# Loading the next batch's keys and queries on an earlier event in a self-attention stage

## The diff under test

The wait on `valued` (all values matmuls of the previous batch) ahead of the load of keys and queries becomes a wait on `scored` (all column scores of the previous batch). The wait on `valued` now stands behind that load, ahead of the loads of values and context. The transfers, their order and the arithmetic stay as they were.

```diff
@@ -644,8 +644,9 @@
                 def batch(b, s, half, first, last):
                     if not first and not last:
+                        sp.wait_ge(scored, SU * b)
+                        load_self_operands(sp, scr, stacks, b + 1, 1 - s)
                         sp.wait_ge(valued, SU * b)
-                        load_self_operands(sp, scr, stacks, b + 1, 1 - s)
                         load_values(b + 1, 1 - s)
                         context.load(sp, io, b + 1, 1 - s)
                     if not first:
```

## What the kernel has to compute

```python
q, k = rope(proj(WQ_w, WQ_b)), rope(proj(WK_w, WK_b))
v = proj(WV_w, WV_b)
scores = einsum('bhqd,bhkd->bhqk', q, k) / sqrt(8)
scores = where(causal, scores, -inf)
out = einsum('bhqk,bhkd->bhqd', softmax(scores), v)
x = x + out.reshape(B, T, D) @ Wo_w.T + Wo_b
...
K, V = context @ wk + bk, context @ wv + bv      # for the cross-attention that follows
```

## Baseline

| what | value |
| --- | --- |
| time, median of 3 runs | 1042.48 us (1040.18 to 1046.12) |
| the profiled execution: time, span | 1041.73 us, 1039.9 us |
| busy over the span: TensorE, VectorE, ScalarE, GpSimd | 90%, 80%, 57%, 15% |
| 100 to 250 us: TensorE busy in each 30 us | 26.28 to 28.10 us |
| the same: VectorE busy, DMA share | 18.50 to 20.89 us, 0.56 to 0.85 |
| 250 to 280 us, 280 to 310 us: DMA share | 0.89, 0.51 |
| the same: granted TensorE clock | 0.79, 0.50 |

### Its profile

How to read it: one execution, slowest core, us unless ns; L and a number is a source line. 1 busy time by engine, 2 the same in 40 slices (tenths; PEclk the granted TensorE clock), 3 DMA queues, 4 the chain that set the end, 5 groups by cost and what they waited for, 6 DMA issues and landing times. The chain is left out here.

```text
span 1039.9 us, 25944 instructions
## 1 busy us (share of the span) xinstructions
PE 934.9 (90%) x8720; PEld 463.0 (45%) x8720; DVE 829.6 (80%) x1930; ACT 595.3 (57%) x697; POOL 160.4 (15%) x231
## 2 busy tenths in 40 slices
PE   2749999999389999999999999999999997999998
PEld 1324555555123333333333333333333333888887
DVE  7945667665589999999999999999999953655554
ACT  2414444445316667777777777777777786422221
POOL 7555223333100000000000000000000002300000
PEclk9979999999659999999999999999999997899999
DMA  5361666667753223241423132413232200000000
GB/s 159 124 194 46 231 233 226 230 233 244 194 195 88 40 40 78 41 77 39 77 39 77 39 75 40 77 38 73 42 68 47 40 2 1 1 11 1 10 10 10
DMA packets 55049, 90.68 MB, mean 87 GB/s; under 512 B 8288, under 2 KB 39264, under 8 KB 54616
## 3 DMA queue, kind: packets, MB, share of 16 engines
q1 hardware_dynamic: 55000, 90.04, 33.1%
HBM read 50.46 MB, written 37.98 MB: 85 GB/s over the span
## 5 line engine op out<-in xcount | busy, mean ns | idle before, releaser
L1298 DVE TENSOR_REDUCE x_pmax<-ring 128x1 f32<-128x400 f32 (+1 forms) x1024 | 516.5, 567 | 18.7 <-PE ring L1143 10.8
L1260 ACT ACTIVATE x_probs<-S 128x1024 f32<-128x1024 f32 (+1 forms) x416 | 423.6, 1026 | 159.3 <-PE S L1187 153.7
L1143 PE MATMUL ring<-x_k,x_q 51*128 51x400 bf16 (+1 forms) x1024 | 240.1, 345 | 28.5 <-DMA x_v<-scr_v 11.0
L1163 PE MATMUL U<-x_probs,x_v 128*9 128x256 f32 (+1 forms) x3328 | 258.9, 383 | 0.5 <-ACT x_u L1251 0.3
L1187 PE MATMUL S<-x_q,x_k 54*128 54x256 bf16 (+1 forms) x1664 | 165.2, 277 | 1.0 <-ACT x_probs L1260 0.8
L1143 PEld LDWEIGHTS ring<-x_k,x_q 51*128 51x128 bf16 x1024 | 85.6, 94 | 127.5 <-DVE x_pmax L1298 89.3
L1187 PEld LDWEIGHTS S<-x_q,x_k 54*128 54x128 bf16 (+1 forms) x1664 | 49.3, 96 | 162.9 <-issue 93.0
L791 ACT ACTIVATE s_probs<-S 128x1024 f32<-128x1024 f32 x64 | 51.6, 811 | 80.1 <-PE S L731 78.9
L1508 ACT ACTIVATE e_silu<-S 128x512 f32<-128x512 f32 x64 | 38.3, 598 | 100.9 <-PE S L1443 100.9
L1274 POOL TENSOR_TENSOR x_mparts<-x_nmax,x_zero 128x8 bf16<-128x8 f32 x32 | 6.4, 200 | 533.4 <-DVE x_nmax L1302 533.4
L1163 PEld LDWEIGHTS U<-x_probs,x_v 128*9 128x9 f32 (+1 forms) x3328 | 49.7, 89 | 80.0 <-issue 77.6
(11 more groups left out here) (172 smaller groups left out, 880.5 us busy)
## 6 DMA issues: line engine op xcount, KB each, us to landing
scr_ks<-c_k SPq DMA_DIRECT2D x48, 400.2 KB, 6.6
x_k<-scr_ks SPq DMA_DIRECT2D x64, 300.2 KB
scr_v<-c_v SPq DMA_DIRECT2D x8, 936.0 KB, 7.8
x_v<-scr_v SPq DMA_DIRECT2D x32, 234.0 KB
c_ctx<-in_ctxT SPq DMA_DIRECT2D x8, 800.5 KB, 6.5
e_wd<-scr_ks_self SPq DMA_DIRECT2D x8, 384.0 KB, 4.3
x_q<-scr_qs SPq DMA_DIRECT2D x64, 48.0 KB
scr_qs_self<-x_k SPq DMA_DIRECT2D x10, 256.0 KB, 3.8
```

The costliest lines, as they stand in the source:

```text
L1143: pe.matmul(ring[r][:, 0:CW[c]], qb[g][rows, j, qt * P:(qt + 1) * P], kb[g][rows, j, CO[c]:CO[c] + CW[c]], start=True, stop=True)\
L1163: mm = pe.matmul(U[32 * t:32 * t + VW, 0:T], vv[g][0:m, kt, t, :], probs[0:m, (g * KT + kt) % 4, par, j * T:(j + 1) * T], start=(kt == 0), ...
L1260: act.activation(probs[0:m, u % 4, :, :], S[0:m, u % 2, :, :], ACT.Exp)\
L1298: dve.tensor_reduce(pmax[:, par, 2 * j + qt, c:c + 1], ring[r][:, 0:CW[c]], AX.X, ALU.max).then_inc(drained, 1)
```

## On the chip

Faster: a run takes 0.92% less time than it did.

The changed kernel takes 1033.56 us (median of 6 runs, 1032.37 to 1034.68) against 1042.45 us for the kernel before (6 runs): 8.9 us less, a ratio of 0.9908 with a 95% interval of 0.9888 to 0.9928. The profiled execution has a span of 1031.6 us, 8.3 us less than before.

What follows compares the result with a forecast made beforehand. The prediction took TensorE to set the pace of self-attention, with 7.7 us of waits for keys and queries in six batches; 1042.5 less 7.7 gave about 1035 us, 8 times in 10 between 1032 and 1040.5.

Steps and rivals of the forecast that it cites:

- The waits vanish: Self-attention, six looped batches: TensorE's waits for keys and queries, 7.7 us in all, the longest 1.8, should all go.
- How much sooner the load starts: SyncE's key and query transfers, issued at 193.62 in the batch shown, would start at about 191.3, 2.3 us earlier.
- to spare before the row scores: In the batch shown, operands would be there at about 197.3, before TensorE reaches the row-score matmul at 198.37.
- the wait per batch: TensorE's wait ahead of the first row scores: 1.28 us in the batch shown, 1.8 at the longest.
- Nothing else holds the row scores: Self-attention: VectorE's copy of the turned tile ends at 198.84, before the first row scores' result would come.
- TensorE as busy 27 to 28 us of every 30: Self-attention stage: TensorE sets the pace, its gaps short except one in each of the six looped batches.
- The rest of SyncE's queue: Values, context and the stores behind them move forward with the keys and cost no new wait.
- The end moves as well: The saving should reach the end, since the query stage starts when the self-attention stage ends.
- The slower outcome of the forecast: Earlier loads meet previous stores, land no sooner; clock 0.50 around query stage lasts longer: about 1048 us; slower by over 0.5%: 0.04.

## Afterwards

### Why the prediction was right

The main cause is the time at which the next batch's keys and queries land. TensorE paces the self-attention stage, and in each of the six looped batches it stood still ahead of the first row scores (of which VectorE takes the next batch's maxima) until they were there. Issued on the previous batch's last column scores instead of on its values matmuls, they land in time. Summed over the six batches, the time from the turn (the matmuls just ahead) to the row scores falls by 8.67 us, and the stage is 8.66 us shorter; the kernel went from 1042.45 to 1033.56 us, where 1035 within 1032 to 1040.5 was forecast.

- **The waits vanish.** The forecast read 7.7 us of waits in six batches from the list of waits and expected all to go. They did: the list of the changed kernel has none, and a kernel without these loads in the loop has the same stage to 0.04 us (161.03 against 161.07 us).
- **How much sooner the load starts.** The forecast took 2.3 us from the gap between the two events. SyncE issued the keys 193.62 - 187.44 = 6.18 us after its transfer of the maxima before and 185.70 - 181.86 = 3.84 after: 2.34 us sooner. The second query transfer then starts at 187.3 and lands 4.1 us later in the median, at about 191.4, with 1.2 us to spare before the row scores at 192.63; about 1 was forecast.
- **The size of the saving.** The one term mis-sized was the wait per batch, taken as the profile's idle time before the matmul: 1.28 us in the batch read, where the batch gained 1.44. The idle time counts from the end of the turn's last matmul, but here a row-score matmul that need not wait starts before the turn ends: 0.22 us after its two matmuls begin, while these last 0.38. The 0.16 us a batch make the 0.96 us between 7.7 and 8.66. The longest wait, too, was not 1.78 but 1.95 us, still less than the 2.34 by which the load moved.
- **Nothing else holds the row scores.** The conclusion held, the reading behind it did not quite. The forecast let VectorE's copy of the turned tile, which comes ahead of the maxima, end before the first row scores would be done. After the change the copy ends at 193.25 and the first row scores are done at 193.12; the maxima follow without a gap. It cost no time that shows: from the first row scores to the next sums it is 2.95 or 2.96 us in either kernel. The forecast also read TensorE as busy 27 to 28 us of every 30, where the profile has 26.28 to 28.10; nothing hangs on it.
- **The rest of SyncE's queue.** Values, context and stores moved forward with the keys without a new wait, as forecast. With the keys left early and the others put back by 1.8 us the stage took 161.06 us and the kernel 1032.5, so their advance brings nothing that shows. With the order turned round, values and context ahead of the keys, the kernel took 1067.76 us.
- **The end moves as well.** What follows the stage took 778.44 us before and 778.47 after. The query stage's transfers started earlier by as much as the stage ended earlier, and the granted clock over that remainder stayed at 0.96. The slower outcome of the forecast, about 1048 us, had the earlier loads meet the previous stores and land no sooner; in fact keys and queries took 4.1 to 4.2 us from issue to landing, against 4.2 to 4.5 before, so they landed sooner by all of their advance.

The page DMA: Bandwidth & Descriptors of the Trainium skill, in its Rules for kernel authors, advises to issue a transfer early and wait on its semaphore late. The trace agrees, with 8.66 us gained from an issue 2.34 us sooner at an unchanged place of the wait.

### What to carry to other kernels

Issue a load on the event that frees its own buffer, not on a later one that frees other buffers of the same batch, and put the transfer that is wanted first at the head of the in-order queue. To price such a move, compare the advance of the issue with the wait at the consumer: here the advance (2.34 us) exceeded even the longest wait (1.95), the whole of the waits was the gain, and leaving the loads out altogether brought no more (1032.68 us against 1033.56). Read the wait from start to start of the instructions on both sides, and compare it with a run or a batch that does not wait, not from the idle time alone.

### What the runs showed of the hardware

With the keys issued behind values and context, TensorE idled 3.8 to 4.2 us in each of the six batches, and in each the granted clock fell to 0.50, 1.2 GHz. It fell during the idle time or within 0.7 us after it, and stayed there for most or all of the row scores and some of the work behind them. From the first row scores to the next sums that cost 1.2 to 1.9 us a batch, on top of the wait. The waits of the kernel before, 0.9 to 1.8 us of idle time, left the clock at 1.00 throughout the stage. So a stall two to four times as long cost more than its own length: the waits grew by 16.0 us and the stage by 26.2.

The page TensorE: Matmul & The Clock Gate of the Trainium skill, in Part 1: The HAM clock gate, describes a gate that lets half of the clock pulses through after the array has idled. The granted 0.50 around and after stalls of 3.8 to 4.2 us agrees with it.

Behind 944 KB of values and context the queries took 5.8 us from issue to landing in the median, against 4.2 to 4.5 us in the kernel before. So the transfers' place in the queue was paid twice: once in the later issue (1.4 us) and once in the longer flight (1.3 to 1.6 us), which together make the 2.7 us by which each batch's wait grew.
